# First tiles projected weight by weight on transposes by TensorE, projections two steps ahead, and the down weights loaded in parts

**Profile.** How to read it: one execution, slowest core, us unless ns; L and a number is a source line. 1 busy time by engine, 2 the same in 40 slices (tenths; PEclk the granted TensorE clock), 3 DMA queues, 4 the chain that set the end, 5 groups by cost and what they waited for, 6 DMA issues and landing times.

```text
span 1019.2 us, 14458 instructions; the slowest of 8 cores (1009.9 to 1019.2 us)
## 1 busy us (share of the span) xinstructions
PE 873.2 (86%) x5220; PEld 400.7 (39%) x5220; DVE 341.1 (33%) x525; ACT 202.8 (20%) x432; POOL 239.3 (23%) x186
## 2 busy tenths in 40 slices
PE   0008878999999998896991999999999999999995
PEld 0003334444444444343440344444444444444442
DVE  1001375775767775554410121211212111111110
ACT  0004222343433433331320111111111110000000
POOL 4002222645555464423220000000000001111111
PEclk9999998999999999898996899999999999999998
DMA  9991332666577769645269521222221101323231
GB/s 155 172 165 32 73 80 54 166 138 114 125 168 143 135 116 186 114 85 104 63 112 160 91 40 26 39 42 42 42 42 27 37 1 62 105 93 113 93 114 62
DMA packets 103637, 95.00 MB, mean 93 GB/s; under 512 B 88848, under 2 KB 88976, under 8 KB 102544
## 3 DMA queue, kind: packets, MB, share of 16 engines
q0 software_dynamic: 16976, 72.56, 30.3%
q1 hardware_dynamic: 86592, 21.51, 14.2%
HBM read 85.34 MB, written 16.78 MB: 100 GB/s over the span
## 4 chain that ended last, share of the span: by engine, by line
PE 76%; DMA 9%; another core or an unknown queue 7%; DVE 2%; issue 2%; POOL 2%; ACT 1%; SPq 0%; DVEq 0%; ACTq 0%; POOLq 0%
PE p_b L174 23%; PE p_b L373 16%; PE p_b L308 16%; PE p_b L317 16%; DMA s_qT<-s_q 3%; DMA s_gu<-wgu 3%; DMA s_xT<-s_xln 2%; POOL s_xln L751 1%; PE p_P L233 1%; DVE s_wo L497 1%; PE p_b L295 1%; PE p_b L210 1%; PE p_b L254 1%; PE p_b L249 1%
## 5 line engine op out<-in xcount | busy, mean ns | idle before, releaser
L308 PE MATMUL p_b<-s_x2T,s_gu 128*128 128x512 bf16 x768 | 184.5, 384 | 23.0 <-DMA s_gu<-wgu 23.0
L317 PE MATMUL p_b<-s_x2T,s_gu 128*128 128x512 bf16 x768 | 181.4, 379 | 0.0
L373 PE MATMUL p_b<-s_wd,s_hff 128*128 128x512 bf16 x768 | 165.9, 379 | 1.1 <-DVE s_hff L510 1.1
L510 DVE SCALAR_TENSOR_TENSOR s_hff<-p_b,s_act 128x512 bf16<-128x512 f32 x96 | 66.3, 691 | 280.3 <-PE p_b L317 273.4
L174 PE MATMUL p_b<-s_wg,s_xT 128*128 128x512 bf16 x288 | 69.3, 397 | 85.7 <-DMA s_xT<-s_xln 85.7
L308 PEld LDWEIGHTS p_b<-s_x2T,s_gu 128*128 128x128 bf16 x768 | 75.6, 99 | 115.5 <-issue 27.0
L649 ACT ACTIVATE s_act<-p_b 128x512 f32<-128x512 f32 x96 | 57.3, 598 | 302.1 <-PE p_b L308 302.0
L373 PEld LDWEIGHTS p_b<-s_wd,s_hff 128*128 128x128 bf16 x768 | 75.1, 98 | 92.0 <-issue 1.6
L317 PEld LDWEIGHTS p_b<-s_x2T,s_gu 128*128 128x128 bf16 x768 | 75.1, 98 | 90.7 <-issue 0.5
L751 POOL TENSOR_SCALAR s_xln<-s_x,s_mv,s_rs 128x1024 bf16<-128x1024 f32 x18 | 68.0, 3776 | 177.9 <-ACT s_rs L594 177.9
L780 POOL TENSOR_SCALAR s_a<-s_xr,s_mv,s_rs 128x1024 bf16<-128x1024 f32 x16 | 60.4, 3775 | 77.3 <-ACT s_rs L594 77.3
(11 more groups left out here) (71 smaller groups left out, 669.5 us busy)
## 6 DMA issues: line engine op xcount, KB each, us to landing
s_gu<-wgu POOLq DMA_DIRECT2D x24, 512.0 KB, 5.9
s_x<-xs POOLq DMA_DIRECT2D x18, 512.0 KB, 6.4
s_xr<-xs POOLq DMA_DIRECT2D x16, 512.0 KB, 7.3
x2d<-s_xr POOLq DMA_DIRECT2D x16, 512.0 KB, 8.4
s_xr<-x2d POOLq DMA_DIRECT2D x16, 512.0 KB, 4.3
out<-s_xr POOLq DMA_DIRECT2D x32, 256.0 KB, 2.3
s_wd<-wdn POOLq DMA_DIRECT2D x1, 6144.0 KB, 42.0
s_wg<-wg POOLq DMA_DIRECT2D x2, 1024.0 KB, 15.9
```

Of the source, the lines that this page charges most:

```text
L308: mm = t.matmul(to[:], s_gu[hc % NGU][:, T * j:T * (j + 1)], s_x2T[:, 4096 * qd + 512 * j:4096 * qd + 512 * (j + 1)], start=(j == 0), stop ...
L317: mm = t.matmul(to[:], s_gu[hc % NGU][:, D + T * j:D + T * (j + 1)], s_x2T[:, 4096 * qd + 512 * j:4096 * qd + 512 * (j + 1)], start=(j == ...
L373: mm = t.matmul(to[:], s_hff[:, 2048 * hc + T * ts:2048 * hc + T * (ts + 1)], s_wd[:, D * hc + 512 * hf:D * hc + 512 * (hf + 1)], start=(h ...
L510: v.scalar_tensor_tensor(s_hff[:, 2048 * hc + 512 * qd:2048 * hc + 512 * (qd + 1)], bank["fu", u][:], SCL * SCL, s_act[u % 2][:], ALU.mult ...
```

**Old kernel.**

| | before |
|---|---|
| time, median of 3 | 1022.32 us (1020.25 to 1023.29) |
| profiled execution: its time, span of its slowest core | 1020.75 us, 1019.2 us |
| spans of the 8 cores | 1009.9 to 1019.2 us |
| TensorE busy | 873.2 us (86%) |
| VectorE, GpSimd, ScalarE busy | 341.1, 239.3, 202.8 us |
| chain that ended last: TensorE, DMA | 76%, 9% of the span |
| TensorE busy from 0 to 77.3 us | 1.77 us |
| TensorE busy from 250 to 300 us, granted clock | 50.0 of 50 us, 1.00 |
| TensorE busy from 540 to 560 us, granted clock | 0.01 of 20 us, 0.56 |
| longest wait of TensorE | 75.5 us, the first `s_xT` |
| transfers that the GpSimd queue made, their bytes | 72.56 MB |

**Computes.**

```python
def layernorm(x): return (x - mean(x)) / sqrt(var(x) + 1e-5)

# x: [1, 16384, 1024] f32; 16 heads of 64
z = layernorm(x)
q, k, v = z @ Wq.T, z @ Wk.T, z @ Wv.T        # split into heads
a = sigmoid(z @ Wg.T)
h[t] = a[t][:, None] * h[t-1] + k[t][:, None] * v[t][None, :]   # 64 x 64 for each head
y[t] = q[t] @ h[t]
x = x + (layernorm(y) * gamma + beta) @ Wo.T

z = layernorm(x)                              # w_gate, w_up: [3072, 1024] int32, w_down: [1024, 3072] int32
x = x + (silu(z @ w_gate.T / 127) * (z @ w_up.T / 127)) @ (w_down.T / 127)
```

**Modification.** The first four tiles (`NPRO`) are transposed by TensorE against an identity instead of by DMA, their rows come over SyncE's queue, and their projections are made weight by weight (all gates, all values, all keys, the queries of two), with buffers for them in the space of `s_x2T`. VectorE normalises them. From then on step n projects tile n+2 at its end rather than tile n+1, and scores and output halves alternate. The mean over rows of `s_wo` is taken before gamma is folded in, and one instruction for each block does both fold and centring. The down weights come in 12 parts, each behind one load of `s_gu`. The read-out itself (its order by kind in banks opened by a zero product) is the same in both kernels.

```diff
+NPRO = 4
...
+    early = [at(f"s_early{i}", [T, D], BF16, offset=x2T_base + 8192 + 2048 * i) for i in range(12)]
+    s_cm = at("s_cm", [T, D], F32, offset=x2T_base + 8192)
+    xT_of = early[0:4] + [s_xT[i % 2] for i in range(NPRO, NTI)]
+    V_of = early[4:6] + [s_V[i % 2] for i in range(2, NTI)]
+    k_of = early[6:8] + [s_k[i % 2] for i in range(2, NTI)]
+    Er_of = early[8:11] + [s_Er] * (NTI - 3)
+    E_of = [None, None, early[11]] + [s_E] * (NTI - 3)
...
+        def turned(i):
+
+            t.wait_ge(d_n, i + 1)
+            if i == 0:
+                t.wait_ge(id_ld, 16)
+            else:
+                t.wait_ge(d_t, 2 * i)
+            for b in range(8):
+                mm = t.matmul(p_P[b // 4][:, T * (b % 4):T * (b % 4 + 1)],
+                              s_xln[i % 2][:, T * b:T * (b + 1)], s_ident[:], start=True, stop=True)
+            mm.then_inc(t_mm, 1)
...
+            if i < NPRO:
+                t.wait_ge(d_t, 2 * i + 2)
+            else:
+                t.wait_ge(xT_t[i % 2], 16 * ((i - NPRO) // 2 + 1))
...
+        def output(i, hf):
+            o = i - NWU
+            if hf == 0:
+                t.wait_ge(yT_t[o % 2], 16 * (o // 2 + 1))
             if o == 0:
-                t.wait_ge(d_o, 4)
-            for hf in range(2):
-                rows(turn("w", 2 * o + hf), s_wo, s_yT[o % 2], hf).then_inc(w_mm, 1)
-
-        def out_weights(step):
-
-            if step == 0:
-                t.wait_ge(wo_ld, 16)
-                t.wait_ge(d_set, 5)
-                lhs = s_q[0]
-            else:
-                t.wait_ge(d_gam, 1)
-            for hf in range(2):
-                to = turn("o", 2 * step + hf)
-                for j in range(8):
-                    mm = t.matmul(to[:], lhs[:, T * j:T * (j + 1)] if step == 0 else c_mean,
-                                  s_wo[:, 4096 * hf + 512 * j:4096 * hf + 512 * (j + 1)],
-                                  start=(j == 0), stop=(j == 7))
-                mm.then_inc(o_mm, 1)
+                t.wait_ge(d_o, 1 + hf)
+            rows(turn("w", 2 * o + hf), s_wo, s_yT[o % 2], hf).then_inc(w_mm, 1)
+
+        def out_weights():
+
+            t.wait_ge(wo_ld, 16)
+            for step in range(2):
+                t.wait_ge(d_bc, step + 1)
+                for hf in range(2):
+                    to = turn("o", 2 * step + hf)
+                    for j in range(8):
+                        mm = t.matmul(to[:], s_y[step][:, T * j:T * (j + 1)],
+                                      s_wo[:, 4096 * hf + 512 * j:4096 * hf + 512 * (j + 1)],
+                                      start=(j == 0), stop=(j == 7))
+                    mm.then_inc(o_mm, 1)
...
-        for n in range(-1, NTI - 1):
-            a, c, w = n + 1, n, n - 1
-            gates(a)
-            if w >= NWU:
-                output(w)
-            if c >= NWU:
-                scores(c, 0)
-                scores(c, 1)
-            values(a, 0)
-            if c >= NWU:
-                scores(c, 2)
-                scores(c, 3)
-            values(a, 1)
-            decays(a)
-            if n == 2:
-                out_weights(1)
-            if c >= NWU:
-                read_out(c)
-            keys(a)
-            if c >= 0:
-                state(c)
-            if a >= NWU:
-                queries(a)
-            if n == 1:
-                out_weights(0)
-
-        gate_unit(0)
-        up_unit(0)
-        output(NTI - 2)
-        scores(NTI - 1, 0)
-        scores(NTI - 1, 1)
-        gate_unit(1)
-        scores(NTI - 1, 2)
-        scores(NTI - 1, 3)
-        up_unit(1)
-        gate_unit(2)
-        up_unit(2)
-        read_out(NTI - 1)
-        for u in (3, 4, 5):
+        def unit(u):
             gate_unit(u)
             up_unit(u)
-        output(NTI - 1)
-        for u in range(6, len(UNITS)):
-            gate_unit(u)
-            up_unit(u)
-        t.wait_ge(wd_ld, 16)
+
+
+        for i in range(NPRO):
+            turned(i)
+            gates(i)
+            if i >= 1:
+                decays(i - 1)
+        values(0)
+        decays(NPRO - 1)
+        for i in range(1, NPRO):
+            values(i)
+        for i in range(NPRO):
+            keys(i)
+            if i >= NWU:
+                state(i - NWU)
+        for i in range(NWU, NPRO):
+            queries(i)
+        out_weights()
+
+        for n in range(NPRO - 2, NTI):
+            a, c, w = n + 2, n, n - 1
+            if a < NTI:
+                gates(a)
+            else:
+                unit(4 * (n - (NTI - 2)))
+            scores(c, 0)
+            scores(c, 1)
+            if w >= NWU:
+                output(w, 0)
+            scores(c, 2)
+            scores(c, 3)
+            if w >= NWU:
+                output(w, 1)
+            if a < NTI:
+                decays(a)
+            read_out(c)
+            if c < NTI - 1:
+                state(c)
+            if a < NTI:
+                values(a)
+                keys(a)
+                queries(a)
+            elif n == NTI - 2:
+
+                unit(1)
+                unit(2)
+                unit(3)
+            else:
+                unit(5)
+                unit(6)
+                output(c, 0)
+                output(c, 1)
+        for u in range(7, len(UNITS)):
+            unit(u)
+        t.wait_ge(wd_ld, 192)
...
+        def x_normal(i):
+            x = s_x[i % 2] if i < NWU else s_xr[i % 2]
+            v.wait_ge(a_rs[0], i + 1)
+            if i >= 2:
+                v.wait_ge(t_mm, i - 1)
+            v.tensor_scalar(s_xln[i % 2][:], x[:], s_mv[0][i % 2][:, 0:1], s_rs[0][i % 2][:],
+                            ALU.subtract, ALU.mult).then_inc(d_n, 1)
+
+        def x_turned(i):
+            v.wait_ge(t_mm, i + 1)
+            for b in range(2):
+                v.tensor_copy(xT_of[i][:, 512 * b:512 * (b + 1)], p_P[b][:]).then_inc(d_t, 1)
...
-        def fold_gamma():
-            v.wait_ge(o_mm, 2)
-            for hf in range(2):
-                v.tensor_copy(s_bw[:, 512 * hf:512 * (hf + 1)], bank["o", hf][:]).then_inc(d_o, 1)
-            for j in range(8):
-                w2 = s_wo[:].rearrange("p (f j c) -> p f j c", f=2, j=8)[:, :, j, :]
-                ins = v.tensor_scalar(w2, w2, s_gam[:, j:j + 1], None, ALU.mult)
-            ins.then_inc(d_gam, 1)
...
         def centre(hf):
-            v.wait_ge(o_mm, 3 + hf)
+
+            v.wait_ge(a_o, 3 + hf)
             if hf == 0:
-                v.wait_ge(d_gam, 1)
                 v.wait_ge(o_mm, 4)
             for j in range(8):
                 sl = slice(4096 * hf + 512 * j, 4096 * hf + 512 * (j + 1))
-                ins = v.tensor_tensor(s_wo[:, sl], s_wo[:, sl], bank["o", 2 + hf][:], ALU.subtract)
+                ins = v.scalar_tensor_tensor(s_wo[:, sl], s_wo[:, sl], s_gam[:, j:j + 1],
+                                             s_cm[:, 512 * hf:512 * (hf + 1)], ALU.mult, ALU.subtract)
             ins.then_inc(d_o, 1)
...
+        for i in range(NPRO):
+            x_statistics(i)
+            if i >= 1:
+                x_turned(i - 1)
+            x_normal(i)
...
+        for n in range(NPRO - 2, NTI):
+            a, c, w = n + 2, n, n - 1
+            if a + 1 < NTI:
+                x_statistics(a + 1)
+            if a >= NTI:
+                hidden(4 * (n - (NTI - 2)))
+            masked(c, 0)
+            masked(c, 1)
             if w >= NWU:
                 residual(w, 0)
-            if c >= NWU:
-                masked(c, 0)
-                masked(c, 1)
+            masked(c, 2)
+            masked(c, 3)
             if w >= NWU:
                 residual(w, 1)
-            if c >= NWU:
-                masked(c, 2)
-                masked(c, 3)
-            if n == 2:
+                x2_statistics(w)
+            else:
                 centre(0)
-            if w >= NWU:
-                x2_statistics(w)
-            keys(a, 0)
-            if c >= NWU:
-                y_statistics(c)
-            keys(a, 1)
-            if n == 2:
+            y_statistics(c)
+            if w < NWU:
                 centre(1)
-            if c >= 0:
+            if c < NTI - 1:
                 update(c)
-            if a >= NWU:
+            if a < NTI:
+                keys(a, 0)
+                keys(a, 1)
                 queries(a, 0)
                 queries(a, 1)
-            if n == 1:
-                fold_gamma()
-        hidden(0)
-        residual(NTI - 2, 0)
-        masked(NTI - 1, 0)
-        masked(NTI - 1, 1)
-        residual(NTI - 2, 1)
-        masked(NTI - 1, 2)
-        masked(NTI - 1, 3)
-        hidden(1)
-        x2_statistics(NTI - 2)
-        hidden(2)
-        y_statistics(NTI - 1)
-        hidden(3)
-        hidden(4)
-        hidden(5)
-        residual(NTI - 1, 0)
-        residual(NTI - 1, 1)
-        x2_statistics(NTI - 1)
-        for u in range(6, len(UNITS)):
+            elif n == NTI - 2:
+                hidden(1)
+                hidden(2)
+                hidden(3)
+            else:
```

(191 more changed lines are left out.)

143 lines of the change are left out of this document (81 added, 62 removed).

**After the run.** The edit saved 9.5% of the run time.

The new kernel takes 924.57 us (median of 4 runs, 924.21 to 924.63), against 1022.28 us of the kernel before in the same comparison. The ratio is 0.9046, 95% interval 0.9030 to 0.9061: 97.7 us less, where 91 us were forecast.

A forecast was written before the change was run, and what follows sets the result against it. TensorE was taken to bound the kernel almost everywhere, its arithmetic nearly unchanged, so the sum is over its waits. 56 + 14 + 24 - 3 = 91 us saved, so 1022 - 91 = 931 us, range 908 to 962.

The forecast's parts named there:

- the start: Up to the loop's first scores: four tiles turned on TensorE, loop near 90 us, first scores near 94; saves about 56 us.
- That transfers crawl beside the weight loads: At the start: first transposed tile lands behind 10 MB of weights, until about 75 us; transposes crawl until weights are in.
- The middle: Projections two steps ahead give query transposes a whole step; most of the 16.2 us of `s_qT` waits goes, say 14 us.
- The hand-over: To the feed-forward: with `s_wd` in 512 KB parts `s_gu` arrives in time; 23.0 us go, plus 1 or 2 slow clock.
- Costs: Turning products, fuller use of VectorE in the first steps and new small waits: 3 us together, against the savings.
- The ways to end slower: At the start and in the 16 steps: starved x rows and transposes, TensorE blocked on VectorE; about 1035 us; slower 0.03.
- The worst rival: x rows, transposes starve behind weights; VectorE blocks TensorE 8 us in each of 16 steps; about 1035 us; slower 0.03.

**Why the prediction was right, and where its terms were off.**

**Main cause.** TensorE's work is nearly unchanged (868.1 us busy, 873.2 before), and its waits went. The largest part, 50.4 of the 96.2 us between the two profiled executions, is the start. The old kernel's first transposed tile travelled for 61 us beside 10 MB of weight loads and let TensorE begin at 75.5 us. The new kernel turns the first four tiles on TensorE, which begins its gates at 17.9 us, and has the gates of all four tiles to make while the value and key weights land. Both halves are needed. With every transposing DMA replaced by a plain one in pieces of 256 bytes, the old kernel took 1009.1 us and the new one 922.6 us; the latter without turning on TensorE took 962.4 us (39.7 more), and with turning but tile by tile 944.3 us (21.7 more).

**That transfers crawl beside the weight loads: right.** The plain copies crawled as the transposes did, to 75.6 us, so the transposition is not what is slow. When the old kernel with copies held the 8 MB of later weight loads back, the first tile started TensorE at 24.7 us, and the kernel took 1003.2 us instead of 1009.1, since the second tile then crawled in its place. The Trainium skill, "DMA: Bandwidth & Descriptors", section "Queues, rings and completion order", says that each transfer engine takes turns between its queues packet by packet. By that rule a queue whose packets carry few bytes gets few bytes beside one whose packets carry many. The landing times of the plain copies in the old kernel agree: 61.8 us for the first, issued beside the weights, and 3.1 to 3.3 us for the three issued after them. No run here shows the turns of single packets.

**The start, forecast 56 us, measured 50.4 us.** I put the first scores at 94 us in the new kernel and the same point of the old one at 149 us. The new kernel is there at 104.7 us. The old one would be there at 150.8 us, 46.1 us later: it comes to the read-out of its first own tile 35.1 us later, and has 11.0 us more of work ahead of it then. So the old point was right and the new one 10.7 us too early, and the 4.3 us that the steps to tile 11 gave on top were not forecast. The new point is late mainly by one missed wait. In ScalarE's program the inverse deviation of tile 4 stood ahead of its work on the gates of tile 3, and the rows of tile 4 had been queued behind `s_wv` and `s_wk`. The timeline of ScalarE in the new kernel (start, duration, line, operation, idle time before it and what ended it):

```profile
42.78 0.20 ACT L691 ACTIVATE s_ec<-p_b 128x16 f32<-128x16 f32 x1
55.55 0.29 ACT L643 ACTIVATE s_lv<-s_mv,s_eps 128x1 f32<-128x1 f32 x1 [12.57 <-DVE s_mv L425]
55.99 0.20 ACT L654 ACTIVATE s_rs<-s_lv 128x1 f32<-128x1 f32 x1
56.10 0.58 ACT L661 ACTIVATE p_b<-p_b 128x512 f32<-128x512 f32 x1
```

The chain of waits of the same kernel names the transfer behind it, which holds it until 53.5 us (start us, us, what):

```profile
11.06 42.44 DMA s_x<-xs
```

ScalarE idled 12.6 us, kept the bank of those gates, and TensorE waited 8.1 us for it; the eight products behind took 3.57 us instead of 1.89. With that instruction pair moved behind the values of tile 1 the new kernel with copies took 913.4 us instead of 922.6, and its first read-out came 9.9 us earlier.

**The middle, forecast 14 us, measured 21.9 us.** The mechanism was right: projections two steps ahead give the query transposes a whole step. But I priced only the waits. The old kernel lost 15.4 us in four waits between 390 and 481 us, and after three of them products on the slow clock: by the timeline eight value products took 3.09 and 3.60 us and eight gate products 3.40 us where 1.90 is usual, and the eight values behind the first two 2.06 and 2.31. That is 5.0 us more, and 15.4 + 5.0 nearly makes up the 21.9 us measured. With copies for the transposes the middle is 21.2 us. There the old slack, put back in the new kernel by issuing key and query transfers a step later, cost 11.3 us in the median and 14.9 us in the profiled execution, all near the hand-over. So the second step ahead is shown for half to two thirds of the middle. The rest stays open. It may lie in where the loads of feed-forward weights fall: the old kernel issued two of them 2 us ahead of its last query transpose, which took 11.4 us to land, while in the experiment the last query transfer came 31 us after them and took 7.1 us. But the transfer before it, issued 0.1 us ahead of the two loads, took 13.0 us and cost the longest wait, 7.2 us. So the experiment did not escape such meetings, it had fewer of them. That was read from the traces and not tried.

**The hand-over, forecast 24 us, measured 24.8 us.** The wait for `s_gu`, 23.0 us in the kernel before, came from one load of 6 MB ahead of it in the queue. Loading the down weights in 12 parts, alone in the old kernel with copies, took the time from 1009.1 to 984.9 us. That is 24.2 us: its wait for `s_gu`, 22.6 us, and the slow clock behind it. In the kernel before, the eight products behind the wait took 3.46 us and the next eight 1.89, so the slow clock cost 1.6 us there. The granted clock was 0.56 from 540 to 560 us, while TensorE idled, and 0.84 in the next 20 us. The Trainium skill, "TensorE: Matmul & The Clock Gate", section "Part 1: The HAM clock gate", gives 1.2 GHz for an idle array and 2.4 GHz for a busy one. The two durations agree with that but for a little: their ratio is 1.8.

**Costs, forecast 3 us, not measured apart.** The turning products of four tiles take 2.8 us (1.01 us for the first eight, 0.61 us for each of the other three), and waits for VectorE's copies of them 5.0 us; both lie inside the start's balance. What stands outside the stages is the end, 0.9 us lost.

**The ways to end slower did not come.** The worst rival had VectorE block TensorE by 8 us in each of 16 steps. In its loop the new kernel waits for VectorE once for 4.8 us, in the first step, and for 1.1 us in all behind its first scores.

The total was right to 6.4 us (931 forecast, 924.6 measured), and in part by luck, because the errors stood against each other: 6 us too much for the start, 8 too little for the middle, 1 too little for the hand-over and 2 too much for the costs. The mechanism was right in all three stages.

**What to carry to other kernels.**

A small transfer in another queue is not quick because it is small: beside a long queue of bulk loads it can take their whole time (61 us here, 3 us in the middle of the kernel). So what the first product needs should not depend on it. A bulk load that others stand behind should be cut in parts, with the urgent loads between them. While weights arrive one after the other, do everything that the landed one allows before touching the next. And look in every engine's program for an instruction that prepares a later tile, since it can block this one.

When a wait is priced, read the products behind it too: in otherwise dense stretches waits of 2.8 to 23.0 us brought 1.4 to 2.1 us of slow clock each, and one of 1.1 us none.

**What was not expected of the hardware.**

- Transposing DMAs of 128 x 1024 bf16 and plain ones in 256-byte pieces are nearly alike away from bulk loads, 3.1 and 2.9 us to landing in the median for the queries, and both crawl beside the weight loads, 61.0 and 61.8 us. Yet the old kernel is faster with plain ones, by 9.9 us between the profiled executions. Of these, 7.2 us are there at the first read-out, where the first tiles' transfers took 3.2 us in the median instead of 5.6.
- TensorE fed piece by piece pays twice. In the tile-by-tile kernel it was busy 14.33 of the 20 us from 60 to 80 us, at a granted clock of 0.83; the new kernel, whose work by then is queued by weight, was busy all 20 us at 0.94. From 40 to 60 us the granted clocks were 0.63 and 0.80, though TensorE was busy longer in the first, 12.92 us against 10.04: much of that was slow products (6.2 to 6.4 us for sixteen instead of 3.6).
